# Attention on eight cores: the next tile's score matmul is issued before the current tile's row-sum and value matmuls

### What is the reference?

```python
scores = jnp.einsum('bgrqd,bgkd->bgrqk', qg, k_states) / jnp.sqrt(dqk)
causal = jnp.triu(jnp.ones((S, S), dtype=bool), k=1)
scores = jnp.where(causal, -jnp.inf, scores)
attn = jax.nn.softmax(scores, axis=-1)
out = jnp.einsum('bgrqk,bgkv->bgrqv', attn, v_states)
...
x = _layernorm(x + attention(x), axis=-1)      # x: (2, 4096, 2048)
x = _layernorm(x + ffn(x), axis=-1)            # ffn 2048 -> 4096 -> 2048
```

### What does the change do?

The score matmul moves into a helper that is called once before the loop over the key tiles, for tile 0, and then in each iteration for tile kt + 1, behind the issue of the exponential of tile kt and ahead of its mask, row-sum and value matmuls. Buffers, banks and the waits of each instruction keep their form.

```diff
                     first = True
+
+                    def emit_S(kt):
+                        spar = kt % 2
+                        return k.mm(pso[spar][:],
+                                    Kf[g][:, kt * P:(kt + 1) * P],
+                                    Q4[g][:, kin * 512:(kin + 1) * 512],
+                                    True, True,
+                                    waits=[tnegb, tok_kdone, t_q4_last]
+                                    + bankfree[spar],
+                                    inc="s_pe")
+
+                    tsm_next = emit_S(0)
                     for kt in range(nkt):
                         spar = kt % 2
                         epar = kt % 2
-                        tsm = k.mm(pso[spar][:],
-                                   Kf[g][:, kt * P:(kt + 1) * P],
-                                   Q4[g][:, kin * 512:(kin + 1) * 512],
-                                   True, True,
-                                   waits=[tnegb, tok_kdone, t_q4_last]
-                                   + bankfree[spar],
-                                   inc="s_pe")
+                        tsm = tsm_next
                         texp = k.act(E4[epar][:], pso[spar][:], AF.Exp,
                                      scale=CSC, bias=negB[:],
                                      waits=(tsm, tok_E_free[epar]),
                                      inc="s_act")
                         bankfree[spar] = [texp]
+                        if kt + 1 < nkt:
+                            tsm_next = emit_S(kt + 1)
                         tE = texp
```

### What did one profiled run look like?

One profiled execution on the slowest core, in us unless ns is written; L12 is line 12 of the kernel. 1 busy time (PEld: TensorE's weight loads), 2 busy tenths in 40 slices (PEclk: granted clock), 3 DMA queues, 4 the chain that ended last, 5 costly groups with the idle time before them and its releaser, 6 DMA issues.

```text
span 5321.1 us, 29192 instructions; the slowest of 8 cores (5294.2 to 5321.1 us)
## 1 busy us (share of the span) xinstructions
PE 2453.7 (46%) x8568; PEld 869.6 (16%) x8568; DVE 1203.1 (23%) x2296; ACT 769.9 (14%) x1097; POOL 205.4 (4%) x182
## 2 busy tenths in 40 slices
PE   0133332333444533545455555555554447734663
PEld 0022221111111111111111111111121223322221
DVE  0144443432221124111211111111111141154021
ACT  0022222000111110111111111111001011111011
POOL 0000000011000000000000000000000000000000
PEclk9955555555555555555555555555677768856987
DMA  8644441122111120010110010000556511001342
GB/s 94 117 136 138 134 135 46 34 70 72 63 55 56 40 67 16 24 48 32 40 32 32 32 40 32 24 24 24 174 192 214 194 63 48 32 0 38 114 141 87
DMA packets 98203, 392.79 MB, mean 74 GB/s; under 512 B 7488, under 2 KB 23872, under 8 KB 74752
## 3 DMA queue, kind: packets, MB, share of 16 engines
q0 software_dynamic: 19712, 101.49, 9.0%
q10 hardware_dynamic: 23040, 159.39, 8.8%
q1 hardware_dynamic: 55296, 130.04, 7.5%
HBM read 372.08 MB, written 75.50 MB: 84 GB/s over the span
## 4 chain that ended last, share of the span: by engine, by line
PE 39%; DVE 19%; DMA 13%; ACT 12%; issue 9%; another core or an unknown queue 3%; POOL 2%; DVEq 1%; ACTq 1%; POOLq 0%; SPq 0%
PE pso L104 16%; ACT e L125 8%; PE pup L104 7%; PE plq L104 6%; DMA wdnb<-wdnT_d 3%; PE pw L104 3%; ACT scrA L125 2%; DMA wob<-wo_bf_dram 2%; POOL wqb L136 2%; DVE l L155 2%; PE ptrw L108 2%; PE pdkv L104 2%; DMA wqf<-w_down 2%; DMA wqf<-w_up 1%
## 5 line engine op out<-in xcount | busy, mean ns | idle before, releaser
L125 ACT ACTIVATE e<-pso,negB 128x512 bf16<-128x512 f32 x576 | 395.7, 687 | 2096.5 <-PE pso L104 2096.5
L104 PE MATMUL plq<-e,onescb 128*1 128x512 bf16 x576 | 335.5, 583 | 646.9 <-ACT e L125 443.3
L104 PE MATMUL pso<-e,vt 128*128 128x512 bf16 x1152 | 595.1, 620 | 0.0
L140 DVE TENSOR_TENSOR e<-e,masks 128x512 bf16<-128x512 bf16 x128 | 54.5, 426 | 1650.1 <-ACT e L125 1650.1
L104 PE MATMUL pso<-q,kf 128*128 128x512 bf16 x576 | 365.1, 634 | 1.0 <-DVE negB L112 1.0
L108 PE MATMUL ptrw<-iden,wqb 128*128 128x128 bf16 x1024 | 129.5, 306 | 450.2 <-POOL wqb L136 382.5
L104 PE MATMUL pw<-wob,otb 128*128 128x512 bf16 x1024 | 241.8, 399 | 187.8 <-DMA otb<-outf_dram 127.5
L104 PE MATMUL pup<-wdnb,hbuf 128*128 128x512 bf16 x1024 | 251.3, 394 | 120.0 <-DMA wdnb<-wdnT_d 89.2
L104 PE MATMUL pup<-wqs,xqf 128*128 128x512 bf16 x1024 | 254.1, 405 | 66.2 <-ACT scrA L125 65.2
L104 PEld LDWEIGHTS plq<-e,onescb 128*1 128x1 bf16 x576 | 45.6, 79 | 1141.7 <-issue 1141.7
L108 PE MATMUL pup<-idenf,scrA 128*128 128x128 f32 x384 | 92.1, 421 | 263.6 <-DVE scrA L136 259.8
(11 more groups left out here) (143 smaller groups left out, 1884.6 us busy)
## 6 DMA issues: line engine op xcount, KB each, us to landing
wob<-wo_bf_dram SPq DMA_DIRECT2D x32, 2048.0 KB, 9.2
wlf<-w_up ACTq DMA_DIRECT2D x32, 1024.0 KB, 4.8
wlf<-w_down ACTq DMA_DIRECT2D x32, 1024.0 KB, 5.0
wqf<-w_up ACTq DMA_DIRECT2D x32, 1024.0 KB, 4.8
wqf<-w_down ACTq DMA_DIRECT2D x32, 1024.0 KB, 5.0
wdnb<-wdnT_d SPq DMA_DIRECT2D x128, 256.0 KB, 2.8
wo_bf_dram<-w_o POOLq DMA_DIRECT2D x1, 16384.0 KB, 154.0
xb<-x_seq POOLq DMA_DIRECT2D x32, 512.0 KB, 5.2
```

What stands on the lines that cost most here:

```text
L104: lambda e: e.matmul(ps, lhsT, rhs, start=start, stop=stop),
L125: lambda e: e.activation(dst, src, func, **kw),
L140: return self.emit(eng, lambda e: e.tensor_tensor(dst, a, b, op=op), waits, inc=inc)
```

### How long did it take before?

| | before |
|---|---|
| time, median of 3 runs | 5328.1 us (5320.44 to 5344.13) |
| profiled execution | 5322.65 us, span 5321.1 us |
| TensorE matmuls busy | 2453.7 us (46% of the span) |
| VectorE busy | 1203.1 us (23%) |
| ScalarE busy | 769.9 us (14%) |
| granted TensorE clock, 1000 to 3500 us | 0.50 |
| granted TensorE clock, 4000 to 4100 us | 0.81 |

### What did the forecast say?

The prediction took a chain through the exponential to bound each attention tile. Loops of 1,782 us would fall to 748 (164 + 30 + 149 + 370 + 35), so 1,034 us go: 4,300 us, range 4,220 to 4,580.

### Did it help?

Change in run time: -19.4%.

The kernel takes 4289.7 us after the change (median of 9 runs, 4278.2 to 4321.0), against 5324.6 us before (median of 10): a ratio of 0.806, 95% interval 0.8039 to 0.8081. That is 1,035 us less; 1,034 were forecast, and 4,289.7 lies in the range.

A forecast was written before the change was run, and what follows sets the result against it.

The forecast's parts named there:

- the wait for the exponential is removed and nothing is added: Attention key tile: TensorE's idle time before the row-sum matmul, 0.98 us plain and 1.58 masked, goes at no added work.
- a gapless TensorE is granted the faster clock after some 3 tiles of a head: Attention loops: each head runs some 3 tiles at 1.2 GHz, 92 slow tiles x 1.77 = 164 us, the rest at 2.4.
- the chain over two tiles: Plain attention tiles at 2.4 GHz: exponential, row sum, values and score set 1.04 us a tile, 356 tiles making 370 us.
- a tile takes 1.76 us at 1.2 GHz: Slow attention tiles: TensorE's starts, 0.52 + 0.82 for row sum and values and about 0.42 for the score, make 1.76 us.
- had the clock stayed at 1.2 GHz: Case for the attention loops: 576 tiles x 1.77 and the filling leave about 4,580 us; one chance in five.
- masked tiles take 1.33 us: Masked attention tiles at 2.4 GHz: 112 of them at 1.33 us each, 149 us together.
- the loops fall from 1,782 to 748 us: All attention key-tile loops: 448 plain and 128 masked tiles hold 1,782 us before and 748 after, so 1,034 us go.
- The way to slower: Between heads: weight conversion, exposed by shorter loops, takes back the gain and adds collisions, about 5,380 us; slower 0.02.

### Why was the prediction right?

The main cause of the measured outcome is that the score matmul left the path from one exponential to the next, so that TensorE no longer waits for the exponential in a plain tile (but for the first of a head); a gapless TensorE then also gets its faster clock. The 1,035 us come from both, and four kinds of tile separate them. All are plain tiles (a key tile without a mask), score to score; a head is one block of 128 query rows with one of the 4 groups, 4 to 32 key tiles. The old order at 2.4 GHz comes from a run that only put three extra score matmuls into TensorE's wait of each tile; it took 4,867 us:

| | at 1.2 GHz | at 2.4 GHz |
|---|---|---|
| old order | 2.96 us | 2.11 us (extra matmuls in the wait) |
| new order | 1.91 us (first tiles of a head) | 1.06 us |

In either column the order is worth 1.05 us a tile, in either row the clock 0.85. An estimate from this, which prices a head's first and last tile like the others: 576 tiles x 1.05 = 605 us for the order; the 441 of 544 distances between exponentials that began at 2.4 GHz x 0.85 = 375 us for the clock; and the masks, 0.60 us on each of 128 tiles before and about 0.20 after, 51 us. Together 1,031 us. Measured, the loops over the key tiles fell from 1,797 to 758 us and the time between them stayed (697 and 699).

*That the wait for the exponential is removed and nothing is added.* Right. TensorE's waits for exponential and mask in the attention stage fell from 647 to 54 us. With the score moved back by a single place, behind the row sum, a plain tile took 1.69 us at the same clock of 1.00, and the kernel 4,678 us: an earlier place is not enough, the score has to be ahead of what waits for the exponential.

*That a gapless TensorE is granted the faster clock after some 3 tiles of a head.* Right: 0.50 at the start of a head and 1.00 some 7 us later in the head that was looked at, after matmuls without idle time, and 103 of 544 distances began at 1.2 GHz, 3.2 in a head. The Trainium skill, "TensorE: Matmul & The Clock Gate", section "Part 1: The HAM clock gate", says that the throttled clock is the default and that activity releases it. The trace agrees: in the old order with 0.98 us of idle time in each tile the stage stayed at 0.50, and with extra matmuls in that time it ran at 1.00 behind the first tiles of a head.

*That the chain over two tiles, through the exponential, sets 1.04 us at 2.4 GHz.* The prediction let one tile's exponential, row sum and values, and then the score of the tile after next, set the pace, 2.06 us for two tiles by its terms (1.03 each), and took TensorE's own starts to be shorter. The size was right (1.06), and the limit was another. With the score issued two tiles ahead (4,258.6 us) the exponential was done 0.36 us before the row sum that reads it, and a tile still took 1.06 us. TensorE's issue is the limit: 0.22 us from one value matmul to the next and on to the score, but 0.31 from the score to the row sum and 0.31 from the row sum to the values. I had counted 0.27 for the row sum once, behind it, and nothing extra ahead of it. In the old order the place ahead of the row sum was hidden in the wait, so the rows read of before did not show it. That the size came out is partly luck: with the measured 0.31 the chain through the exponential also comes to 2.12 us for two tiles (0.69 + 0.15 + 0.31 + 0.22 + 0.22 + 0.53), so here the two limits lie within 0.01 us of each other.

*That a tile takes 1.76 us at 1.2 GHz.* Too small, from the same step: score to row sum is 0.56 us, not 0.42, which makes 1.91. The sum hardly shows it, since a head's first two exponentials follow each other by only 0.78 us (both scores are ready): the 103 slow distances took 165 us, 1.61 each, where 1.77 was forecast. It would have shown had the clock stayed at 1.2 GHz, a case to which I gave one chance in five and a gain of 750 us: by 1.05 a tile the gain would have been about 605 us, and at most 77 more from the masks (0.60 x 128). The 750 was off by its own terms too, 576 x 1.77 and 35 for filling, which give 728. By this estimate the time would have been 4,640 us or more, above the range, so the range did not hold that case.

*That masked tiles take 1.33 us.* At 2.4 GHz they took 1.26 on average (84 distances, 106 us), but a head's last tile took 3.33 from its exponential to the reciprocal.

*That the loops fall from 1,782 to 748 us.* They fell from 1,797 to 758. Both sums were 10 to 15 us short, so their difference, 1,034 against 1,039, came out closer than either. In the second, the plain tiles were priced 11 us too high and the masked ones with the filling of the heads 21 too low. That much of the agreement is luck.

*The way to slower, that the weight conversion between the heads is exposed.* It did not occur: reciprocal to next exponential took 699 us, after 697, and TensorE's wait for the converted weights 383.2, after 382.5.

### What carries over to other kernels?

Where one engine's in-order queue holds a step that feeds another engine and steps that wait for that engine's answer, issue the feeding step of the next round ahead of the first waiting step; one place later and the loop is closed again. Price the new loop by the start-to-start distances of the busy engine, and remember that a distance ahead of an instruction that always waited can't be read from the old trace. Where the granted clock stood at 0.50 beside idle time in every round, count the removed idle time and the clock as two gains (here about 605 and 375 us).

### What did the runs show of the hardware?

The row-sum matmul, whose weight is a single column of ones, costs 0.09 us more than its neighbours on either side at 2.4 GHz (0.31 against 0.22). In the tile of the timeline after, its weight load starts 0.01 us before its matmul, and so does the load behind it, for the values, whereas the load for the score starts 0.22 us ahead. The Trainium skill, "TensorE: Matmul & The Clock Gate", section "Part 2: What happens when you issue a matmul", says that TensorE pulls weight loads ahead of matmuls in flight when their row groups don't conflict or the load goes to the background weight buffer; the trace agrees for the 128-column loads within a row of such matmuls, and not for the load of one column, nor for the one behind it. The extra goes with the row sum and not with the score: with the score behind the row sum, it is 0.31 from the row sum to the score and 0.23 on to the values. A wait is not the reason: behind a head's first tile the value matmul behind the row sum has none, and with the score two tiles ahead the row sum's was long over, and both kept 0.31. Why the load isn't pulled ahead there was not tried.

With the score behind the row sum, the clock kept 1.00 with 0.55 us of idle time in each plain tile of 1.69, and fell to 0.50 in the masked tiles behind them, where TensorE waited 1.15 us for the mask. The old order, with 0.98 in 2.96, stayed at 0.50 in the whole stage.
